# One float32 count product per tile instead of three bfloat16 products, with its weighted one-hots made on ScalarE

## The chip, the cores and the metric

The kernel runs on one core of one Trainium2 chip. The metric is the device time of one execution in microseconds (us), the median of several runs. A core has TensorE (PE, its weight loads are PEld in the profile), VectorE (DVE), ScalarE (ACT), GpSimd (POOL) and SyncE (SP), each with a program of its own; they meet at semaphores. The profile adds 16 DMA engines.

## What is computed

A graph layer block on 6250 nodes of 256 features and 206250 weighted edges, sorted by destination, then a mixture-of-experts block of eight experts (the second half, which the change does not touch):

```
norm = edge_weight * rsqrt(deg_out[src] * deg_in[dst] + EPS)
def gcn_layer(x, W, b):                    # twice: W6, b6 and W7, b7
    msg = (x @ W)[src] * norm[:, None]
    return relu(segment_sum(msg, dst) + b)
x = x + gcn_layer(gcn_layer(layernorm(x))) @ Wp + bp
x = x + experts(layernorm(x))              # top 2 of 8
```

## The kernel before

**Two ways to sum the edges.** The edges lie in tiles of 128. The first 720 tiles are summed by dense products: for each chunk of 30 tiles an adjacency matrix of 49 blocks of 128 sources (width 135, float32) is built in `adj`, two buffers in turn, and then applied to the whole feature table with 49 products of 128x257 (`apply_step`, L1933). The other tiles go in groups of 8: POOL gathers the source rows by indirect DMA (`gathers`, L873, a ring of four groups, refilled when the group's sums are done), DVE makes their selection matrices (`next_matrix`, L1199 to L1210), PE sums them (`sums`, L1953) and joins pairs of groups (`combine`, L1965).

**Layer 1's loop** runs over the 720 tiles; layer 2 loads the finished chunks from memory again. In iteration t each engine does its part, in the order of the code:

- PE (`build_tile`): waits until tile t has been added, builds tile t+2 into one of two PSUM banks (`ps_b`), applies about two blocks of the chunk before (26 of 30 iterations have such a step), and at 8 of 60 iterations does a group's sums.
- DVE: `add_tile(t)` adds the built 128x343 counts into the chunk's window, at an offset that it reads into registers ten tiles at a time (`tile_offsets`, L1177). Then `tile_one_hots(t+3)` makes three one-hots for a tile ahead (rings of three): `ohk` of the source-and-destination key (343 wide), `ohl` of the source's low bits (128 wide), and `parts[0]`, the same times the weight's first bfloat16 part. Then, at 8 of 60 iterations, `next_matrix`.
- ACT: `tile_parts(t+3)` waits for those one-hots and makes the other two parts from `ohl` (L1632, two activations). Behind them in the same queue stand the copies of sums (L1614, L1621) and the zeroing of used windows (`zero_chunk`, L1624, four pieces a chunk).

The weight of an edge is split into three bfloat16 parts (`w3f`), so a tile's count matrix is the sum of three bfloat16 products of 128x128 by 128x343, all in one PSUM bank (L1925). A PE product waits for `onehot_made` and `parts_made`, a DVE addition for `built`, and a build for `added` of two tiles before. After 30 tiles SP stores the chunk; a chunk's first addition waits until the last piece of its buffer has been zeroed.

Of the kernel before, what the change touches and what calls it, by code (L numbers as in the profile page):

```python
# [6 lines left out]
BF16 = mybir.dt.bfloat16  # L7
# [15 lines left out]
OH_RING = 3  # L23
# [30 lines left out]
def ceil_div(a, b):  # L54
    return -(-a // b)
# [21 lines left out]
def gnn_moe_kernel(nc, A):  # L77
# [10 lines left out]
    FULL, REM = NG // GPI, NG % GPI * TG // DU  # L88
    NPAIR = ceil_div(N, PT * P)
# [22 lines left out]
    with ExitStack() as ctx:  # L112
# [76 lines left out]
        OHK_W = OH_RING * (KEYS + 1) // 2  # L189
        PART_W = OH_RING * 3 * P // 2  # L190
        CM_W = 2 * P
        OHL_W = OH_RING * P // 2
# [5 lines left out]
        arena = sb("arena", [P, GAT_W + OHK_W + PART_W + CM_W + OHL_W + OHG_W + XP_W + A_W + SC_W])  # L198
        o_ohk = GAT_W
        o_part = o_ohk + OHK_W  # L200
        o_cm = o_part + PART_W
        o_ohl = o_cm + CM_W
        o_ohg = o_ohl + OHL_W
# [11 lines left out]

        ohk = area(o_ohk, OHK_W).bitcast(BF16).rearrange("p (r n) -> p r n", r=OH_RING)[:, :, 0:KEYS]
        parts = area(o_part, PART_W).bitcast(BF16).rearrange("p (r i n) -> p r i n", r=OH_RING, i=3)
        ohl = area(o_ohl, OHL_W).bitcast(BF16).rearrange("p (r n) -> p r n", r=OH_RING)
# [4 lines left out]
        w3f = area(o_sc + 2 * DTX, 3 * DTX).rearrange("p (i t) -> p i t", i=3)  # L223
# [174 lines left out]
        onehot_made, parts_made, built, added = (sem(n) for n in ("onehot_made", "parts_made", "built", "added"))  # L398
# [537 lines left out]
        def _(dve):  # L936
# [652 lines left out]
        def _(act):  # L1589
# [227 lines left out]
            with act.If(bad < 1):  # L1817
                act.wait_ge(late_used, 1)
                for t in range(OH_RING):
                    tile_parts(t)  # L1820
# [489 lines left out]
```

## Time and profile before

| | |
|---|---|
| three runs | 3930.61, 3961.45, 3961.46 us; median 3961.45 |
| the profiled execution | 3957.03 us, its span 3955.2 us |
| layer 1's loop (first to last addition) | 382.2 to 1821.8 us of the span |
| PE busy, whole span | 2887.4 us (73%) |
| DVE, ACT, POOL busy | 1911.8, 1312.2, 2000.1 us |

A group's row gives its line, engine, names and shape, its count, then busy time and mean ns of one, then the idle time of the engine just before it and what ended it. Ends of matmuls are modelled; "remote" and "issue" stand where the profile names no releaser. Lines are those of the kernel before.

### The profile page before, as it was taken

To read this page: it belongs to the slowest core of one execution; us is meant where nothing else is said; L and a number is where in the kernel's file an instruction comes from. 1 tells how busy PE (TensorE), PEld (TensorE's weight loads), DVE (VectorE), ACT (ScalarE), POOL (GpSimd) and SP (SyncE) were. 2 spreads that over 40 slices of the span, in tenths; PEclk is the share of its full clock that TensorE was granted. 3 is DMA by queue.
4 is the path that set the end of the run, shared out by engine and by line. 5 is a ranking of instruction groups with operands and counts; after the bars stand their busy time and mean duration, and the time that the engine had idled before them with its cause. 6 is when DMAs were issued, how large, how long until landed. Compare 5 with 4: busy or idle time off the path is not lost. (4 is left out here: it accounts for less than half of the span.)

```text
span 3955.2 us, 54880 instructions
## 1 busy us (share of the span) xinstructions
PE 2887.4 (73%) x17013; PEld 2044.1 (52%) x17013; DVE 1911.8 (48%) x6562; ACT 1312.2 (33%) x3437; POOL 2000.1 (51%) x2012
## 2 busy tenths in 40 slices
PE   4574578787787777777556778778887774589995
PEld 3563245445455444454334555556555552278884
DVE  9997456666666665663210134344442444552210
ACT  5677344444444444441210000000000000045552
POOL 0001555545455455556526666666666555446763
PEclk8897799889999899998777889888888885699998
DMA  3013343444443443444634566556555546334434
GB/s 103 9 35 97 117 151 117 151 142 120 145 149 115 144 147 112 149 147 155 206 101 135 166 187 191 186 163 204 187 179 182 163 132 200 87 69 67 70 65 100
DMA packets 198573, 527.94 MB, mean 133 GB/s; under 512 B 40428, under 2 KB 128260, under 8 KB 192036
## 3 DMA queue, kind: packets, MB, share of 16 engines
q0 software_dynamic: 106176, 263.88, 26.6%
q1 hardware_dynamic: 89540, 245.64, 17.4%
q10 hardware_dynamic: 2592, 15.16, 1.0%
q8 instruction: 132, 2.16, 0.2%
q14 instruction: 133, 1.09, 0.1%
HBM read 380.37 MB, written 150.56 MB: 134 GB/s over the span
## 5 line engine op out<-in xcount | busy, mean ns | idle before, releaser
L873 POOL DMA_INDIRECT arena<-table,src_i x1792 | 1714.6, 957 | 1340.7 <-PE bank L1953 582.9
L1933 PE MATMUL bank<-arena 128*128 128x257 f32 x4704 | 1255.7, 404 | 81.9 <-issue 47.9
L1933 PEld LDWEIGHTS bank<-arena 128*128 128x128 f32 x4704 | 914.3, 203 | 293.8 <-issue 154.6
L1925 PE MATMUL bank<-arena 128*128 128x343 bf16 x2160 | 475.8, 334 | 363.7 <-DVE arena L1190 188.7
L1632 ACT ACTIVATE arena<-arena 128x128 bf16<-128x128 bf16 x1440 | 489.9, 393 | 591.8 <-DVE arena L1172 453.3
L1190 DVE TENSOR_TENSOR arena<-arena,bank 128x343 f32 x720 | 366.3, 509 | 582.4 <-remote 316.4
L1925 PEld LDWEIGHTS bank<-arena 128*128 128x128 bf16 x2160 | 188.2, 101 | 635.0 <-DVE arena L1190 362.2
L1953 PE MATMUL bank<-arena,s_all 128*32 128x257 f32 x3584 | 340.0, 432 | 43.5 <-issue 26.7
L1614 ACT COPY zs<-bank 128x257 f32<-128x257 f32 x112 | 41.0, 366 | 669.0 <-remote 549.6
L897 POOL DMA_INDIRECT acc<-arena x105 | 177.6, 1692 | 159.8 <-ACT arena L1747 134.7
L1172 DVE TENSOR_SCALAR arena<-iota_b,arena 128x128 bf16<-128x128 bf16 x720 | 235.8, 327 | 0.0
L1896 PE MATMUL bank<-arena 128*128 128x150 bf16 x1616 | 149.5, 253 | 110.7 <-DVE arena L1029 80.9
L1170 DVE TENSOR_SCALAR arena<-iota_key,arena 128x343 bf16<-128x343 bf16 x720 | 227.8, 316 | 0.0
L1953 PEld LDWEIGHTS bank<-arena,s_all 128*32 128x32 f32 x3584 | 132.9, 119 | 168.5 <-issue 104.4
L2140 PE MATMUL bank<-arena 128*128 x840 | 201.4, 383 | 14.5 <-ACT arena L1747 14.4
L2131 PE MATMUL bank<-arena 128*128 128x128 f32 x1680 | 210.8, 279 | 0.6 <-issue 0.6
L1442 DVE COPY arena<-arena 128x1024 f32 x105 | 74.9, 722 | 269.3 <-PE bank L2131 200.9
L2131 PEld LDWEIGHTS bank<-arena 128*128 128x128 f32 x1680 | 201.9, 197 | 1.0 <-issue 0.9
L1896 PEld LDWEIGHTS bank<-arena 128*128 128x128 bf16 x1616 | 129.8, 108 | 132.1 <-DVE arena L1029 112.4
L1171 DVE TENSOR_SCALAR arena<-iota_b,arena 128x128 bf16<-128x128 bf16 x720 | 185.8, 258 | 0.0
L864 POOL PARTITION_ALL_REDUCE bad_all<-bad_f x1 | 0.4, 381 | 357.3 <-DVE bad_f L1162 357.3
L1624 ACT COPY arena<-zero 128x2160 f32<-128x2160 f32 (+1 forms) x96 | 149.8, 1563 | 85.5 <-remote 68.2
(240 smaller groups left out, 3075.9 us busy)
## 6 DMA issues: line engine op xcount, KB each, us to landing
chunks<-arena SPq DMA_DIRECT2D x24, 3307.5 KB
arena<-chunks SPq DMA_DIRECT2D x22, 3307.5 KB
arena<-table,src_i POOLq DMA_INDIRECT x1792
zsum<-zc SPq DMA_DIRECT2D x112, 128.5 KB
zrow<-zsum SPq DMA_DIRECT2D x50, 257.0 KB
arena<-in_W ACTq DMA_DIRECT2D x16, 512.0 KB
arena<-chunks ACTq DMA_DIRECT2D x2, 3307.5 KB
rows_x<-arena SPq DMA_DIRECT2D x25, 264.0 KB
```

What stands on the lines that cost most here:

```text
L873: pool.indirect_dma_start(gat[:, r, j, :], None, table[L], bass.IndirectOffsetOnAxis(ap=src_i[:, col:col + 1], axis=0)).then_inc(gathered[ ...
L1170: dve.tensor_scalar(ohk[:, r], iota_key[:, 0:KEYS], key[:, t:t + 1], None, ALU.is_equal)
L1171: dve.tensor_scalar(ohl[:, r], iota_b[:, :], lo_f[:, t:t + 1], None, ALU.is_equal)
L1172: dve.tensor_scalar(parts[:, r, 0], iota_b[:, :], lo_f[:, t:t + 1], w3f[:, 0, t:t + 1], ALU.is_equal, ALU.mult).then_inc(onehot_made, 1)
L1190: dve.tensor_tensor(win, win, ps_b[t % 2].rearrange("p (h w) -> p h w", w=TW), ALU.add).then_inc(added, 1)
L1632: last = act.activation(parts[:, r, i], ohl[:, r], ACT.Copy, scale=w3f[:, i, t:t + 1])
L1896: last = pe.matmul(ps_do, oh_lo[:, r, j // TI, :, j % TI], whi[:, r, j // TI, :, :, j % TI].rearrange("p i n -> p (i n)"), start=False, st ...
L1925: last = pe.matmul(ps_b[t % 2], parts[:, t % OH_RING, i], ohk[:, t % OH_RING], start=(i == 0), stop=(i == 2))
L1933: last = pe.matmul(ps_ap, adj[:, c % 2, h, 0:P], xp[:, h], start=(h == 0), stop=(h == XB_ALL - 1))
L1953: last = pe.matmul(ps_seg[q * WIN:(q + 1) * WIN, :], s_mat[:, r, q * HQ + j], gat[:, r, q * HQ + j], start=(j == 0 and not second), stop=( ...
L2131: last = pe.matmul(ps_h[j % 2][:, c], w1_e[:, j % W1_RING, k, c * P:(c + 1) * P], xeT[:, j % 2, k], start=(k == 0), stop=(k == KD - 1))
L2140: last = pe.matmul(ps_y, hs[:, j % 2, c], w2_of(e, c), start=(c == 0), stop=(c == HC - 1))
```

## The change

Per tile, PE makes one product of float32 operands. ACT alone makes the weighted one-hot, in two activations: `Square(lo - i)`, then `Relu(w - w * square)`, which is w where i equals lo and 0 elsewhere; its ring `ohw` has six tiles, its squares two buffers, and it no longer waits for DVE. DVE makes only the key's one-hot, now float32 out of the same bfloat16 counter, in a ring of four. `ohl`, `parts` and `w3f` go.

```diff
-OH_RING = 3
+OH_RING = 4
+OHW_RING = 6
...
             def tile_one_hots(t):
                 r = t % OH_RING
-                dve.tensor_scalar(ohk[:, r], iota_key[:, 0:KEYS], key[:, t:t + 1], None, ALU.is_equal)
-                dve.tensor_scalar(ohl[:, r], iota_b[:, :], lo_f[:, t:t + 1], None, ALU.is_equal)
-                dve.tensor_scalar(parts[:, r, 0], iota_b[:, :], lo_f[:, t:t + 1], w3f[:, 0, t:t + 1], ALU.is_equal,
-                                  ALU.mult).then_inc(onehot_made, 1)
+                dve.tensor_scalar(ohk[:, r], iota_key[:, 0:KEYS], key[:, t:t + 1], None, ALU.is_equal
+                                  ).then_inc(onehot_made, 1)
...
-            def tile_parts(t):
-                r = t % OH_RING
-                act.wait_ge(onehot_made, t + 1)
-                for i in (1, 2):
-                    last = act.activation(parts[:, r, i], ohl[:, r], ACT.Copy, scale=w3f[:, i, t:t + 1])
-                last.then_inc(parts_made, 1)
+            def square_of(t):
+                if t > 1:
+                    act.wait_ge(ohw_made, t - 1)
+                act.activation(squares[:, t % 2], iota_f[:, :], ACT.Square, scale=-1.0, bias=lo_f[:, t:t + 1]
+                               ).then_inc(squares_ready, 1)
+            def weighted_one_hot(t):
+                act.wait_ge(squares_ready, DEGREE_UNITS + t + 1)
+                if t >= OHW_RING:
+                    act.wait_ge(built, t - OHW_RING + 1)
+                act.activation(ohw[:, t % OHW_RING], squares[:, t % 2], ACT.Relu, scale=neg_w[:, t:t + 1],
+                               bias=w_sb[:, t:t + 1]).then_inc(ohw_made, 1)
...
                 for it in range(LOOP_GROUPS // GPI):
                     for u in range(2 * CT):
                         c, step = chunk_slot(it, u)
-                        if it * 2 * CT + u + OH_RING < DT:
-                            tile_parts(it * 2 * CT + u + OH_RING)
+                        t = it * 2 * CT + u + OHW_RING
+                        if t + 1 < DT:
+                            square_of(t + 1)
+                        if t < DT:
+                            weighted_one_hot(t)
...
                 pe.wait_ge(onehot_made, t + 1)
-                pe.wait_ge(parts_made, t + 1)
-                for i in range(3):
-                    last = pe.matmul(ps_b[t % 2], parts[:, t % OH_RING, i], ohk[:, t % OH_RING], start=(i == 0),
-                                     stop=(i == 2))
-                last.then_inc(built, 1)
+                pe.wait_ge(ohw_made, t + 1)
+                pe.matmul(ps_b[t % 2], ohw[:, t % OHW_RING], ohk[:, t % OH_RING], start=True, stop=True
+                          ).then_inc(built, 1)
```

Before the loop ACT zeroes the first buffer, then makes the first six weighted one-hots and the square of the seventh (before: three tiles' parts, then the zeroing). The scalars that ACT prepares are now the negated weights and the low bits (before: three weight parts and the low bits).

On DVE, around one reading of ten offsets (L1177, now L1174) behind a group's matrices (L1199 to L1210, now L1196 to L1207), there stood, with L1190 (now L1187) the addition:

```order
L1190 TENSOR_TENSOR arena<-arena,bank 128x49x7
L1170 TENSOR_SCALAR arena<-iota_key,arena 128x343
L1171 TENSOR_SCALAR arena<-iota_b,arena 128x128
L1172 TENSOR_SCALAR arena<-iota_b,arena 128x128
L1199 TENSOR_TENSOR arena<-iota_f,rel 128x256
L1205 TENSOR_SCALAR arena<-iota_f,ccol 128x128
L1210 TENSOR_TENSOR s_all<-arena,w_sb 128x256
L1177 TENSOR_LOAD off_i
L1190 ISA
L1190 TENSOR_TENSOR arena<-arena,bank 128x49x7
```

and at the same place there stand now:

```order
L1187 TENSOR_TENSOR arena<-arena,bank 128x49x7
L1169 TENSOR_SCALAR arena<-iota_key,arena 128x343
L1196 TENSOR_TENSOR arena<-iota_f,rel 128x256
L1202 TENSOR_SCALAR arena<-iota_f,ccol 128x128
L1207 TENSOR_TENSOR s_all<-arena,w_sb 128x256
L1174 TENSOR_LOAD off_i
L1187 ISA
L1187 TENSOR_TENSOR arena<-arena,bank 128x49x7
```

Two one-hots are gone between an addition and what follows it; the reading of offsets has not moved. On ACT, at the end of a chunk, with the two last pieces of zeroing (L1624, now L1621) and the copy of a chunk's rows (L1641, now L1645), there stood:

```order
L1621 COPY zc<-bank 128x257
L1632 ACTIVATE arena<-arena 128x128 x2
L1624 COPY arena<-zero 128x1755
L1632 ACTIVATE arena<-arena 128x128 x4
L1624 COPY arena<-zero 128x540
L1641 COPY zcd<-bank 128x257
```

and now, with L1628 the square and L1636 the weighted one-hot:

```order
L1618 COPY zc<-bank 128x257
L1628 ACTIVATE arena<-iota_f,arena 128x128
L1636 ACTIVATE arena<-arena,w_sb 128x128
L1621 COPY arena<-zero 128x1755
L1628 ACTIVATE arena<-iota_f,arena 128x128
L1636 ACTIVATE arena<-arena,w_sb 128x128
L1628 ACTIVATE arena<-iota_f,arena 128x128
L1636 ACTIVATE arena<-arena,w_sb 128x128
L1621 COPY arena<-zero 128x540
L1645 COPY zcd<-bank 128x257
```

Two activations a tile stand where two stood, but those ahead of a piece of zeroing belong to tiles three places further on.

## Rows read from the trace of the kernel before

**Rows 1.** Windows by stage: us, busy time (instructions) by engine, granted clock, DMA

```profile
core 0: us, PE busy (x) PEld busy (x) DVE busy (x) ACT busy (x) POOL busy (x), PEclk, DMA share, GB/s
375.00:530.00 155.00, 85.82 (x435) 44.17 (x436) 74.72 (x275) 62.75 (x149) 92.22 (x96) 0.74 0.40 116
530.00:1823.00 1293.00, 1021.54 (x5764) 641.04 (x5768) 789.18 (x2842) 595.26 (x1504) 676.42 (x704) 0.93 0.44 136
```

**Rows 2.** Groups of instructions in the loop, 530 to 1823 us

```profile
L1933 PE MATMUL bank<-arena 128*128 128x257 f32 x2156 | 577.2, 389 | 0.1
L1632 ACT ACTIVATE arena<-arena 128x128 bf16<-128x128 bf16 x1310 | 446.1, 393 | 525.5 <-DVE arena L1172 423.2 <-issue 100.0
L1925 PE MATMUL bank<-arena 128*128 128x343 bf16 x1968 | 425.3, 329 | 263.1 <-DVE arena L1190 155.6 <-ACT arena L1632 49.7 <-issue 40.9
L1190 DVE TENSOR_TENSOR arena<-arena,bank 128x343 f32 x657 | 334.3, 509 | 502.3 <-remote 271.2 <-PE bank L1925 141.6 <-issue 46.3
```

**Rows 3.** Waits of PE in the same stretch: us in total, times, longest

```profile
PE bank L1925 <- DVE arena L1190: 155.6, 105, 3.8
PE bank L1925 <- ACT arena L1632: 49.7, 53, 3.1
PE bank L1925 <- issue: 40.9, 37, 3.9
PE bank L1925 <- DVE arena L1172: 13.7, 7, 2.6
```

**Rows 4.** Timeline of PE where it does not wait: start, length, instruction

```profile
1003.51 0.61 PE L1925 MATMUL bank<-arena 128*128 128x343 bf16 x3
1003.96 1.03 PE L1933 MATMUL bank<-arena 128*128 128x257 f32 x4
1004.83 0.60 PE L1925 MATMUL bank<-arena 128*128 128x343 bf16 x3
1005.27 1.03 PE L1933 MATMUL bank<-arena 128*128 128x257 f32 x4
```

**Rows 5.** Timeline of ACT around a piece of zeroing

```profile
1019.33 1.99 ACT L1624 COPY arena<-zero 128x2160 f32<-128x2160 f32 x1
1021.22 1.86 ACT L1632 ACTIVATE arena<-arena 128x128 bf16<-128x128 bf16 x6
```

**Rows 6.** Timeline of PE around the same place

```profile
1019.30 1.03 PE L1933 MATMUL bank<-arena 128*128 128x257 f32 x4
1022.06 0.60 PE L1925 MATMUL bank<-arena 128*128 128x343 bf16 x3 [1.73 <-issue]
...
1026.60 0.61 PE L1925 MATMUL bank<-arena 128*128 128x343 bf16 x3 [1.77 <-DVE arena L1190]
```

**Rows 7.** Timeline of DVE, the additions around the same place

```profile
1020.33 0.51 DVE L1190 TENSOR_TENSOR arena<-arena,bank 128x343 f32 x1 [0.96 <-PE bank L1925]
...
1026.03 0.51 DVE L1190 TENSOR_TENSOR arena<-arena,bank 128x343 f32 x1 [4.58 <-remote]
```

**Rows 8.** Timeline of POOL: the last gather of a group, the first of the next

```profile
1023.22 0.95 POOL L873 DMA_INDIRECT arena<-table,src_i  x1 [0.30 <-issue]
1029.39 1.04 POOL L873 DMA_INDIRECT arena<-table,src_i  x1 [5.22 <-PE bank L1953]
```

**Rows 9.** Timeline of DVE, one tile at its own pace

```profile
1015.10 0.51 DVE L1190 TENSOR_TENSOR arena<-arena,bank 128x343 f32 x1
1015.52 0.31 DVE L1170 TENSOR_SCALAR arena<-iota_key,arena 128x343 bf16<-128x343 bf16 x1
1015.74 0.25 DVE L1171 TENSOR_SCALAR arena<-iota_b,arena 128x128 bf16<-128x128 bf16 x1
1015.90 0.31 DVE L1172 TENSOR_SCALAR arena<-iota_b,arena 128x128 bf16<-128x128 bf16 x1
1016.13 0.51 DVE L1190 TENSOR_TENSOR arena<-arena,bank 128x343 f32 x1
```

**Rows 10.** One line, L1177: count, duration ns min/median/max, first and last start us

```profile
L1177 DVEq TENSOR_LOAD <-off_i x72: 1061/1888/6255, 373.1 to 1800.7; - x72
```

**Rows 11.** Groups by shape, whole span: the nearest rows to the new instructions

```profile
L1205 DVE TENSOR_SCALAR arena<-iota_f,ccol 128x128 f32<-128x128 f32 x112 | 32.7, 292 | 198.4 <-PE bank L1965 124.5 <-remote 73.8
L1594 ACT ACTIVATE arena<-iota_f,rel 128x128 bf16<-128x128 f32 x404 | 132.7, 427 | 40.4 <-PE bank L1896 40.0
L1730 ACT ACTIVATE arena<-bank,cols 128x128 f32<-128x128 f32 x210 | 84.3, 456 | 29.0 <-issue 22.1 <-PE bank L2121 6.8
```

More of the change, by code:

```diff
@@ L197, in gnn_moe_kernel @@
         SC_W = 5 * DTX
-        arena = sb("arena", [P, GAT_W + OHK_W + PART_W + CM_W + OHL_W + OHG_W + XP_W + A_W + SC_W])
+        arena = sb("arena", [P, GAT_W + OHK_W + CM_W + OHG_W + XP_W + A_W + SC_W])
         o_ohk = GAT_W
[L200 to L203, printed above, removed]
+        o_cm = o_ohk + OHK_W
+        o_ohg = o_cm + CM_W
         o_xp = o_ohg + OHG_W
@@ L213, in gnn_moe_kernel @@
         cm = area(o_cm, CM_W).rearrange("p (r n) -> p r n", r=2)
-        ohk = area(o_ohk, OHK_W).bitcast(BF16).rearrange("p (r n) -> p r n", r=OH_RING)[:, :, 0:KEYS]
-        parts = area(o_part, PART_W).bitcast(BF16).rearrange("p (r i n) -> p r i n", r=OH_RING, i=3)
-        ohl = area(o_ohl, OHL_W).bitcast(BF16).rearrange("p (r n) -> p r n", r=OH_RING)
+        ohk = area(o_ohk, OHK_W).rearrange("p (r n) -> p r n", r=OH_RING)[:, :, 0:KEYS]
         xp = area(o_xp, XP_W).rearrange("p (h n) -> p h n", h=XB_ALL)
@@ L222, in gnn_moe_kernel @@
         lo_f = area(o_sc + DTX, DTX)
-        w3f = area(o_sc + 2 * DTX, 3 * DTX).rearrange("p (i t) -> p i t", i=3)
+        unread = area(o_sc + 2 * DTX, E8)
+        neg_w = area(o_sc + 2 * DTX, DTX)
+        ohw = area(o_sc + 3 * DTX, OHW_RING * P).rearrange("p (r n) -> p r n", r=OHW_RING)
+        squares = area(o_sc + 3 * DTX + OHW_RING * P, 2 * P).rearrange("p (a n) -> p a n", a=2)
         HIST = DRING * DU
@@ L396, in gnn_moe_kernel @@
         table_in = sems("table_in", 2)
-        onehot_made, parts_made, built, added = (sem(n) for n in ("onehot_made", "parts_made", "built", "added"))
+        onehot_made, ohw_made, built, added = (sem(n) for n in ("onehot_made", "ohw_made", "built", "added"))
         zeroed, chunk_stored = sem("zeroed"), sem("chunk_stored")
@@ L1779, in scalars @@
             def scalars():
-                used = w3f.rearrange("p i t -> p (i t)")[:, 0:E8]
-                act.activation(used, w_sb[:, :], ACT.Relu, scale=-1.0, accum_out=bad_f[:, 4:5]).then_inc(act_checked, 1)
+                act.activation(unread, w_sb[:, :], ACT.Relu, scale=-1.0, accum_out=bad_f[:, 4:5]).then_inc(act_checked, 1)
                 act.wait_ge(act_checked, 1)
-                act.activation(used, w_sb[:, :], ACT.Relu, scale=1.0 / HUGE_EW, bias=minus_one[:, 0:1],
+                act.activation(unread, w_sb[:, :], ACT.Relu, scale=1.0 / HUGE_EW, bias=minus_one[:, 0:1],
                                accum_out=bad_f[:, 5:6]).then_inc(act_checked, 1)
                 act.wait_ge(act_checked, 2)
-                act.copy(lo_f, src_lo[:, 0:DT])
-                act.wait_ge(part_made, 3)
-                act.copy(w3f.rearrange("p i (k t) -> p i k t", t=TI), w3[:, :, 0:DT // TI]).then_inc(scalars_made, 1)
+                act.activation(neg_w, w_sb[:, 0:DT], ACT.Copy, scale=-1.0)
+                act.copy(lo_f, src_lo[:, 0:DT]).then_inc(scalars_made, 1)
             def degree_iteration(it, load, pairs):
@@ L1818, in _ @@
                 act.wait_ge(late_used, 1)
-                for t in range(OH_RING):
-                    tile_parts(t)
                 for i in range(SLICES):
                     zero_chunk(0, *slice_bounds(i))
+                act.wait_ge(scalars_made, 1)
+                square_of(0)
+                for t in range(OHW_RING):
+                    square_of(t + 1)
+                    weighted_one_hot(t)
                 for it in range(LOOP_GROUPS // GPI):
```

7 lines of the change are left out of this document (4 added, 3 removed).

## The prediction

> **What bounds the kernel now.** The change touches only layer 1's loop, so I began with the windows by stage [rows 1]: the loop's main stretch, 530 to 1823 us, takes 1293.0 us, and PE is busy in 1021.54 of them (79%), DVE in 61%, ACT in 46%, POOL in 52%. PE is the nearest to its limit, and some 271 us are not used. The group of the additions has 657 tiles there [rows 2], so a tile takes 1.97 us. In the first 155 us of the loop PE is busy for only 55%; there the loop starts without a chunk to apply, and POOL's gathers (92.22 us in 155) set much of the pace.
>
> Next, PE's own pace. Where PE waits for nothing [rows 4], one tile takes from 1003.51 to 1004.83 us, 1.32 us: 0.45 for the three bfloat16 products (1003.51 to 1003.96), 0.87 for four instructions of the apply step, which are two float32 products, since each float32 product stands in the trace as two instructions (0.217 us each for 257 columns). The apply steps, sums and joins come on top at other places.
>
> Last, why PE stands still. PE's idle time ahead of the builds is 263.1 us [rows 2]. By the waits [rows 3], 155.6 us of it end with a DVE addition (105 times), 49.7 with ACT's parts, 13.7 with DVE's one-hot and 40.9 with nothing that the profile names. The last three, 104.3 us, I read as one chain, one-hots on DVE, then parts on ACT, then the build. The reader sees it in one place: ACT is held by a piece of zeroing of 1.99 us and then makes parts for three tiles in one run from 1021.22 on [rows 5], and PE, done with its products of 1019.30, starts the next build only at 1022.06, with "issue" as the releaser [rows 6].
>
> The waits for additions have two sources. One is the reading of ten offsets into registers, 1.06 us or more, 1.89 in the median [rows 10], which stands on DVE ahead of every tenth addition. The other is stranger: the build that PE starts at 1022.06 takes 0.60 us, yet its addition starts only at 1026.03, after 4.58 us of idle time with "remote" as the releaser [rows 6, 7]. POOL issues the last of a group's eight gathers at 1023.22 and then is idle [rows 8], so the build's completion seems to reach DVE only when those gathers land. Such waits are 271.2 us on DVE [rows 2]. PE rides over a part of each, as it may run two tiles ahead.
>
> **The change, part by part.** All is summed against the profiled execution's 3957.03 us (its span is 3955.2).
>
> *PE's products.* Removed: 0.45 us a tile. Added: one float32 product of 343 columns, two instructions of 0.217 x 343/257 = 0.29, so 0.58. That is +0.13 to +0.14 us a tile; I take 0.14. The builds ran partly at the lower clock: their mean is 329 ns [rows 2], against about 0.31 in the timeline (0.60 for three that start 0.145 apart, [rows 4]), so I add 10%. For the 657 tiles of the main stretch: 0.14 x 1.1 x 657 = **+101 us**. In the first 155 us PE has 45% to spare, and I count nothing there; without that cover it would be 63 more tiles x 0.15 = +9.
>
> *ACT's hand-off.* The builds no longer wait for a chain through DVE, and ACT's ring holds six tiles: when ACT stands in iteration t, the build beside it needs tile t+2 while ACT makes t+6. Four tiles of 1.97 us are 7.9 us of cover, which is more than a piece of zeroing (1.99). So the 104.3 us go, as far as PE then does not meet the next late addition sooner. Nothing to all of it is possible; I take 80%, since three kinds of wait alternate along the loop: **-83 us**.
>
> *ACT's own time.* Before, two activations of about 0.31 us a tile [rows 5]. After, a square with one pointer operand, like the row of 427 ns, and a Relu with two, like the row of 456 ns [rows 11]; the square has to wait for the Relu just ahead of it, so little overlaps: 0.69 to 0.93 us. With four pieces of zeroing a chunk, at most 0.27 us a tile, ACT needs 1.2 us of a tile's 1.97: it has room, and costs nothing. Queued behind its waits for `built` stand the copies of sums, for which PE's joins wait, but the build waited for is one that PE made two iterations before.
>
> *DVE's one-hots.* One tile at DVE's own pace takes 1.03 us: 0.42 addition, 0.22, 0.16 and 0.23 for the one-hots [rows 9]. Two of them, 0.39 us, go. The third becomes float32 out of bfloat16, which no row shows. Below stands its own bfloat16 row, 0.31; above the addition of the same 343 elements out of PSUM, 0.51. Going from 128 bfloat16 (0.25, [rows 9]) to 128 float32 elements (0.292, [rows 11]) costs 0.04, for 343 elements 0.11, so I take 0.40 and a DVE tile of 0.73 us, 0.30 less; by the bounds 0.39 to 0.19 less. Where PE applies, its 1.3 us a tile hide DVE anyway. But at each chunk's end four iterations have no apply step, and PE needs only 0.45 (then 0.58) us: there DVE's pace is the loop's. 22 chunk ends x 4 x 0.30 = 26 us; some of these ends wait for zeroing instead, so **-20 us** (all of them at the bounds: -17 and -34).
>
> The row nearest to this instruction is the bfloat16 one. The Trainium skill's page "VectorE: DVE Perf Modes", section "The perf-mode tier table", speaks against the float32 one-hot: a tensor-scalar operation runs at four elements a cycle in bfloat16 and two in float32. By my estimate from that page the 343 columns cost 89 ns more, which would give 26 us at the chunk ends where the bfloat16 row gives 34; no run here shows it.
>
> *Late additions.* The reading of offsets stays, ahead of the same additions, but it is reached 0.30 us sooner in 66 of these tiles: 20 us at most, I take **-8 us**. And since PE may be two tiles ahead, each of the 105 waits for an addition is up to two longer builds shorter, 2 x 0.14 us: up to 29, I take **-22 us**. This is added work that falls into time in which PE would have stood still. The 4.58 us of a held completion itself stay.
>
> *The clock.* The granted share was 0.93 in the main stretch and 0.74 where PE was busy for 55% [rows 1]. With fewer gaps I take **-10 us**; nothing is possible, and 7% of 1293, 90 us, is the most.
>
> Sum: +101 - 83 - 20 - 8 - 22 - 10 = **-42 us**, 3915 us for the profiled execution. The profiled time stands 4 us under the median of the runs, 3961.45, of which one is 31 us lower; I leave the forecast at the profiled level, 3914.
>
> **The rivals.**
> *The wait moves* (nearly no change). PE no longer waits for ACT, arrives sooner at the next held completion and stands there instead. For it speaks that the additions already end more of PE's waits than ACT does [rows 3], and that POOL starts a group only when sums are done [rows 8], so the holds come with PE's own progress. Half of the hand-off's gain gone, and none from the clock: +101 - 52 - 15 - 4 - 18 = +12, 3969 us.
>
> *PE becomes the bound* (slower). Each build costs more and PE, at 79%, is the fullest engine. If the waits for additions do not shrink at all and only the 49.7 us that the profile puts down to ACT come back, the sum is +101 - 50 - 10 = +41, 3998; with ACT's chain late as well, after the pieces of zeroing, up to +80, 4037. It decides from the point where the waits give back less than 61 us of the 101: then the kernel is slower by over 1%. Against it: 104.3 us hang on the chain that the change cuts.
>
> *A steady PE* (much faster). If the ring of six lets PE run through, the whole 104 go, half of the 155.6 us for additions, 34 at the chunk ends, and with few gaps 30 us of the clock: 101 - 104 - 78 - 34 - 30 = -145, 3812 us. The Trainium skill's page "TensorE: Matmul & The Clock Gate", section "Why this matters for your kernels", asks for a TensorE stream without idle gaps to keep the full clock. The trace agrees, with 0.93 against 0.74.
>
> **How the numbers follow.** About 1% (40 us) is what a measurement of this kernel can tell from no change, as its own runs lie up to 31 us apart. Forecast 0.45 (own range 3885 to 3940, three fifths of it over 1% faster), the wait moves 0.23 (3945 to 3985), PE the bound 0.17 (3985 to 4040, nearly all over 1% slower from 3997 on), a steady PE 0.15 (3800 to 3885). Faster by over 1%: 0.27 + 0.15 = 0.42; slower by over 1%: 0.15; within 1%: the rest, 0.43. The range, 3845 to 3998, leaves out some 0.07 below and 0.12 above.
>
> **What would show it.** Right: the build's group has 1440 instructions, two a tile 0.29 us apart; PE's waits for ACT's line are nearly gone; the one-hot takes about 0.40 us and DVE's own pace is near 0.73; ACT is busy for about 60% of the loop without PE waiting for it; the additions still show long "remote" waits that end with a group's gathers. Wrong, if the waits for additions grow by what those for ACT lose, if the one-hot takes 0.5 us or more, or if the loop's stretch stays near 1440 us from the first to the last addition.

## The result and the profile after

The changed kernel takes 3850.06 us (median of ten runs, 3832.79 to 3860.00), the kernel before 3944.48 us beside it (ten runs, 3930.61 to 3961.46): a ratio of 0.9759, 95% interval 0.9736 to 0.9782, or 94 us less. The forecast was 42 us less; the result lies inside the range, on the faster side: outside the forecast's own 3885 to 3940 and in the band that was given to "a steady PE" (3800 to 3885, chance 0.15).

The profiled execution has a span of 3856.6 us. From the first to the last addition it takes 379.5 to 1723.5 us, 1344.0 us where it took 1439.6: those 95.6 us are nearly all of the 98.6 between the two profiled spans, and what follows the last addition takes 2133 us in both. The windows by stage, as in [rows 1]:

```profile
core 0: us, PE busy (x) PEld busy (x) DVE busy (x) ACT busy (x) POOL busy (x), PEclk, DMA share, GB/s
375.00:530.00 155.00, 101.91 (x396) 54.66 (x397) 61.47 (x154) 74.25 (x165) 94.11 (x98) 0.76 0.41 121
530.00:1724.00 1194.00, 1058.27 (x5071) 720.38 (x5069) 607.36 (x1523) 680.55 (x1488) 675.65 (x703) 0.96 0.47 146
```

The groups of the loop, 530 to 1724 us, beside [rows 2] (L1939 applies, L1932 is the product, L1187 the addition, L1169 the key one-hot, L1628 and L1636 ScalarE's square and Relu):

```profile
L1939 PE MATMUL bank<-arena 128*128 128x257 f32 x2154 | 563.1, 381 | 0.0
L1932 PE MATMUL bank<-arena 128*128 128x343 f32 x1307 | 522.3, 487 | 134.1 <-DVE arena L1187 132.9 <-issue 1.0
L1187 DVE TENSOR_TENSOR arena<-arena,bank 128x343 f32 x654 | 334.2, 511 | 585.6 <-PE bank L1932 240.7 <-remote 199.3 <-issue 84.0
L1636 ACT ACTIVATE arena<-arena,w_sb 128x128 f32<-128x128 f32 x648 | 313.9, 484 | 207.8 <-PE bank L1932 118.8 <-remote 56.6 <-ACT arena L1628 21.1
L1169 DVE TENSOR_SCALAR arena<-iota_key,arena 128x343 f32<-128x343 bf16 x650 | 268.1, 413 | 0.0
L1628 ACT ACTIVATE arena<-iota_f,arena 128x128 f32<-128x128 f32 x646 | 259.4, 402 | 15.9
```

And the waits of PE there, beside [rows 3]:

```profile
PE bank L1932 <- DVE arena L1187: 132.9, 77, 4.7
PE bank L1932 <- issue: 1.0, 1, 1.0
```

PE's idle time in this stretch fell from 1293.00 - 1021.54 = 271.5 us to 1194.00 - 1058.27 = 135.7, by 136 us; its busy time rose by only 36.7 us. The waits for ACT are gone, those for additions are 23 us shorter, and the clock is 0.96 instead of 0.93.

The page does not show what paces the loop. The timelines do. POOL of the changed kernel: the first and the last gather of one group, then the first of the next two groups (in brackets the idle time before it and its releaser; rows between them are left out at the dots):

```profile
978.82 0.94 POOL L872 DMA_INDIRECT arena<-table,src_i  x1 [2.03 <-PE bank L1959]
...
987.74 0.95 POOL L872 DMA_INDIRECT arena<-table,src_i  x1 [0.31 <-issue]
990.84 0.94 POOL L872 DMA_INDIRECT arena<-table,src_i  x1 [2.16 <-PE bank L1959]
...
1002.84 0.94 POOL L872 DMA_INDIRECT arena<-table,src_i  x1 [2.17 <-PE bank L1959]
```

PE and then DVE around the end of the same group:

```profile
985.75 0.74 PE L1932 MATMUL bank<-arena 128*128 128x343 f32 x2
986.33 1.03 PE L1939 MATMUL bank<-arena 128*128 128x257 f32 x4
987.20 0.74 PE L1932 MATMUL bank<-arena 128*128 128x343 f32 x2
987.77 1.03 PE L1939 MATMUL bank<-arena 128*128 128x257 f32 x4
988.74 1.08 PE L1959 MATMUL bank<-arena,s_all 128*32 128x257 f32 x16
991.08 0.84 PE L1932 MATMUL bank<-arena 128*128 128x343 f32 x2 [1.27 <-DVE arena L1187]
```

```profile
990.51 0.51 DVE L1187 TENSOR_TENSOR arena<-arena,bank 128x343 f32 x1 [3.44 <-remote]
```

A group's eight gathers are issued from 978.82 to 988.69. The build of 985.75 ended near 986.5, but its addition starts at 990.51; the sums ended at 989.82, but the gathers that they release start at 990.84. Both come 1.8 and 2.2 us after the last gather's issue ended, together. The semaphore records of this trace have the build's signal at 990.31 and that of the sums at 990.58, and the last steps of the gathers' landing from 990.15 to 990.50. PE's signals are held and let through when the group's gathers have landed, so the next group starts 12.0 us after this one. Where PE has finished the group's tiles and its sums by then, as here, the group takes 12 us whatever PE's work was. Where it has not, as in [rows 7] and [rows 8], the rest of the tiles follow after the release and the group takes longer, often 15 us or more. (The Trainium skill, "Perfetto Trace Analysis", section "DMA Instruction — SWDGE (GPSIMD)", says that the end of such an instruction in a profile is the end of its descriptor generation, not of the transfer. The trace agrees: what waits for the landing goes on about 2 us after that end.)

So I counted, in POOL's timeline, the time from one group's first gather to the next group's, for groups 16 to 95 (79 intervals). Before: 35 of at most 12.2 us, 3 up to 14, 27 up to 17 (mean 15.7), 14 longer (mean 20.4, at the wider spacing of groups), in sum 1167.7 us. After: 53, 5, 11 and 10, in sum 1079.7: 88 of the 95.6 us. The gain is 18 more groups that end with their gathers. They stand at two places: eight groups come in every 60 tiles, and the medians of their eight intervals were 12.0, 16.6, 12.1, 21.4, 12.1, 15.0, 12.1 and 16.1 us and are now 11.9, 12.0, 12.4, 20.5, 12.0, 12.0, 12.0 and 16.4. The table gives the same count for the experiments.

| kernel | ratio to before | up to 12.2 / 14 / 17 / longer | late PE signals, us |
|---|---|---|---|
| before | 1 | 35 / 3 / 27 / 14 | 520 |
| the change | 0.9759 | 53 / 5 / 11 / 10 | 448 |
| e5, the change | 0.9732 | 59 / 4 / 7 / 9 | 361 |
| e15, the change | 0.9734 | 49 / 9 / 11 / 10 | 432 |
| e9, old hand-off, new product | 0.9775 | 39 / 18 / 12 / 10 | 357 |
| e1, three short products | 0.9844 | 49 / 6 / 14 / 10 | 639 |
| e13, four short products | 1.0053 | 11 / 22 / 32 / 14 | 552 |
| e14, half-width product | 0.9682 | 52 / 5 / 12 / 10 | 629 |
| e12, one short product | 0.9472 | 69 / 0 / 9 / 1 | 736 |
| e2, VectorE's work back | 0.9800 | 51 / 11 / 7 / 10 | 405 |
| e3, ring of three and wait | 0.9817 | 53 / 14 / 3 / 9 | 265 |
| e4, VectorE makes both | 0.9612 | 66 / 3 / 0 / 10 | 264 |
| e6, four banks | 0.9631 | 68 / 1 / 1 / 9 | 343 |
| e7, paced gathers | 0.9719 | 58 / 5 / 7 / 9 | 361 |
| e8, both e4 and e6 | 0.9524 | 66 / 3 / 10 / 0 | 284 |
| e10, three short products, four banks | 0.9706 | 37 / 24 / 8 / 10 | 819 |
| e11, half the gathers | 0.9309 | 68 / 1 / 10 / 0 | 57 |
| e16, VectorE makes both, four banks, one short product | 0.9445 | 66 / 1 / 10 / 2 | 1127 |

The last column adds up, from 530 to 1600 us, how late those PE signals are that come more than 0.4 us after the modelled end of their matmul (each is taken with the last matmul of its semaphore that had ended, so where two are held the sum is too low). No signal of ACT or DVE in that stretch of any of these kernels is. Neither column alone gives the time. e16 has the most lateness and is among the fastest. e9 has only four intervals more at 12.2 us than the kernel before: its 79 intervals shrink from 1167.7 to 1104.7 us because longer ones became shorter, and 18 now take 12.2 to 14 us. What pays is the sum of the intervals, not the count at the shortest value alone. Rows of different chips compare only roughly, and on the chip of e1 to e8 there is no trace of the kernel before.

### The profile page after: what moved, and what is told of

The parts are those of the page before. It is cut to its first block and busy times, and to the rows that moved or that the text cites. A ratio compares the mean times of both kernels' runs of the same rounds, so it can differ in the third digit from the quotient of the medians.

```text
span 3856.6 us, 52713 instructions
## 1 busy us (share of the span) xinstructions
PE 2942.4 (76%) x16293; PEld 2137.4 (55%) x16293; DVE 1719.0 (45%) x5122; ACT 1411.0 (37%) x3437; POOL 1998.9 (52%) x2012
## 5 line engine op out<-in xcount | busy, mean ns | idle before, releaser
L1939 PE MATMUL bank<-arena 128*128 128x257 f32 x4704 | 1247.0, 402 | 90.3 <-ACT zcd L1645 46.4
L1939 PEld LDWEIGHTS bank<-arena 128*128 128x128 f32 x4704 | 932.9, 201 | 391.4 <-issue 167.1
L1932 PE MATMUL bank<-arena 128*128 128x343 f32 x1440 | 587.7, 497 | 221.5 <-DVE arena L1187 159.1
L1187 DVE TENSOR_TENSOR arena<-arena,bank 128x343 f32 x720 | 367.8, 511 | 680.5 <-remote 263.7
L1932 PEld LDWEIGHTS bank<-arena 128*128 128x128 f32 x1440 | 268.4, 200 | 372.6 <-DVE arena L1187 245.9
L1636 ACT ACTIVATE arena<-arena,w_sb 128x128 f32<-128x128 f32 x720 | 348.7, 484 | 240.7 <-PE bank L1932 123.0
L1959 PE MATMUL bank<-arena,s_all 128*32 128x257 f32 x3584 | 317.5, 421 | 27.1 <-DMA arena<-table,src_i 14.8
L1169 DVE TENSOR_SCALAR arena<-iota_key,arena 128x343 f32<-128x343 bf16 x720 | 297.1, 413 | 0.0
L1628 ACT ACTIVATE arena<-iota_f,arena 128x128 f32<-128x128 f32 x720 | 289.0, 402 | 20.1 <-remote 2.0
L2146 PE MATMUL bank<-arena 128*128 x840 | 202.0, 384 | 16.1 <-ACT arena L1751 16.1
L1904 PEld LDWEIGHTS bank<-arena 128*128 128x128 bf16 x1616 | 130.7, 108 | 131.1 <-DVE arena L1028 109.6
L2137 PEld LDWEIGHTS bank<-arena 128*128 128x128 f32 x1680 | 202.8, 197 | 1.0 <-issue 1.0
L1621 ACT COPY arena<-zero 128x2160 f32<-128x2160 f32 (+1 forms) x96 | 149.8, 1563 | 137.1 <-remote 89.1
L2146 PEld LDWEIGHTS bank<-arena 128*128 128x128 f32 x840 | 152.4, 191 | 36.3 <-issue 19.5
```

Source lines behind the costliest of these rows:

```text
L1187: dve.tensor_tensor(win, win, ps_b[t % 2].rearrange("p (h w) -> p h w", w=TW), ALU.add).then_inc(added, 1)
L1628: act.activation(squares[:, t % 2], iota_f[:, :], ACT.Square, scale=-1.0, bias=lo_f[:, t:t + 1]).then_inc(squares_ready, 1)
L1636: act.activation(ohw[:, t % OHW_RING], squares[:, t % 2], ACT.Relu, scale=neg_w[:, t:t + 1], bias=w_sb[:, t:t + 1]).then_inc(ohw_made, 1)
L1904: last = pe.matmul(ps_do, oh_lo[:, r, j // TI, :, j % TI], whi[:, r, j // TI, :, :, j % TI].rearrange("p i n -> p (i n)"), start=False, st ...
L1932: pe.matmul(ps_b[t % 2], ohw[:, t % OHW_RING], ohk[:, t % OH_RING], start=True, stop=True).then_inc(built, 1)
L1939: last = pe.matmul(ps_ap, adj[:, c % 2, h, 0:P], xp[:, h], start=(h == 0), stop=(h == XB_ALL - 1))
```

## The experiments

The runs were made on three chips; the kernel before takes 3892 to 3898 us on that of e1 to e8, 3961 us on those of e9 to e12 and e13 to e16. Ratios are to it on the same chip. The expectations of e9 to e12 are in us of the chip of e1 to e8, so their results are put on that chip below, by their ratios and 3895 us.

**e1: the old products on the new hand-off** (ohw becomes bfloat16 as ohk does).

```diff
-        ohk = area(o_ohk, OHK_W).rearrange("p (r n) -> p r n", r=OH_RING)[:, :, 0:KEYS]
+        ohk = area(o_ohk, OHK_W // 2).bitcast(BF16).rearrange("p (r n) -> p r n", r=OH_RING)[:, :, 0:KEYS]
...
-                pe.matmul(ps_b[t % 2], ohw[:, t % OHW_RING], ohk[:, t % OH_RING], start=True, stop=True
-                          ).then_inc(built, 1)
+                for i in range(3):
+                    last = pe.matmul(ps_b[t % 2], ohw[:, t % OHW_RING], ohk[:, t % OH_RING], start=(i == 0),
+                                     stop=(i == 2))
+                last.then_inc(built, 1)
```

> The changed kernel, but with the count product made as before: three bfloat16 products a tile, here of one and the same pair of bfloat16 one-hots (so the weights are rounded and counted three times: the output is another). ScalarE's squares and its ring of six stay. Theories: (A) the change gained by cutting ScalarE's hand-off and pays for its longer product in place: then the short products give that price back, 0.10 to 0.14 us for each of 657 tiles, so 3750 to 3790 us by the profile's 3858. (B) the gain is VectorE's lighter work: it is lighter still here, so about 3840. (C) the longer product lies in time in which TensorE would have stood still: about 3850, as the change.

3834.96 us, ratio 0.9844 (0.9821 to 0.9868). The change on the same chip (e5) takes 3788.03, 0.9732 (0.9695 to 0.9769). So the short products give nothing back: the kernel with less work for PE is 47 us slower. (A) falls, and so does (B); (C) held that they would make no difference. PE's waits (530 to 1718 us, after e5's of 530 to 1669):

```profile
PE bank L1932 <- DVE arena L1187: 79.5, 57, 4.5
```

```profile
PE bank L1933 <- DVE arena L1187: 170.2, 102, 6.2
```

PE stands for the additions, 91 us more than in e5.

**e2: VectorE's two one-hots put back, unread.**

```diff
+                dve.tensor_scalar(idle[:, r, 0], iota_b[:, :], lo_f[:, t:t + 1], None, ALU.is_equal)
+                dve.tensor_scalar(idle[:, r, 1], iota_b[:, :], lo_f[:, t:t + 1], neg_w[:, t:t + 1], ALU.is_equal,
+                                  ALU.mult).then_inc(onehot_made, 1)
```

> The changed kernel with VectorE's two removed one-hots of 128 columns put back, written into tiles that nothing reads. The chain to ScalarE stays cut. (A) costs only at the chunk ends, where VectorE sets the pace: 88 iterations of 0.39 us at most, so 20 to 35 us, 3870 to 3885. (B) the gain of 94 us is mostly lost: 3920 to 3945. (C) 3855 to 3885, as (A).

3821.22 us, ratio 0.9800 (0.9754 to 0.9845): 33 us over e5, as (A) said of the chunk ends (the intervals of e2 and e5 overlap a little, and its four runs lie between 3805 and 3843).

**e3: rings of three, and ScalarE waits for VectorE.**

```diff
-OH_RING = 4
-OHW_RING = 6
+OH_RING = 3
+OHW_RING = 3
...
+                act.wait_ge(onehot_made, t + 1)
```

> The changed kernel with the old hand-off: rings of three for both one-hots instead of four and six, and ScalarE waits for VectorE's one-hot of the tile before it makes the weighted one. Products and VectorE's work stay as changed. (A) and (C) the waits of TensorE for ScalarE come back, some 80 to 100 us: 3930 to 3960, and more if ScalarE's longer 0.89 us a tile is now in the chain (up to 4010). (B) about 3855.

3824.00 us, ratio 0.9817 (0.9758 to 0.9876), 36 us over e5, with intervals that overlap a little, where (A) and (C) wanted 80 or more. Of the 36 us between the two profiled executions only 13 lie in the loop (1301.5 and 1288.4 us from the first to the last addition); the others come after it, where the edit changes nothing. The wait is there again, but small (530 to 1681 us):

```profile
PE bank L1933 <- DVE arena L1187: 40.7, 40, 3.1
PE bank L1933 <- issue: 25.2, 41, 2.3
PE bank L1933 <- ACT arena L1637: 17.2, 17, 1.7
```

The waits for additions went down from e5's 79.5 us as it came, and all of PE's waits ahead of the builds add up to 91 us in both kernels: what PE loses at ACT it does not lose at the held signals.

**e4: VectorE makes both one-hots, ScalarE none.**

```diff
+                dve.tensor_scalar(ohw[:, r], iota_b[:, :], lo_f[:, t:t + 1], w_sb[:, t:t + 1], ALU.is_equal,
+                                  ALU.mult).then_inc(onehot_made, 1)
...
-                            square_of(t + 1)
-                            weighted_one_hot(t)
```

> The changed kernel with the weighted one-hot made by VectorE, one tensor_scalar of 128 columns into float32, in the ring of four; ScalarE makes nothing for the tiles. (A) TensorE has no wait for ScalarE here either; VectorE has 0.2 to 0.3 us a tile more, which counts at the chunk ends: 20 to 25 us, 3870 to 3885. (B) VectorE's tile is back near its 1.0 us: 3920 or more. A third reading, that ScalarE's 680 us of busy time in the loop delay its own copies and zeroing, gives a time below the change's, 3800 to 3840.

3741.55 us, ratio 0.9612 (0.9594 to 0.9631), 46 us under e5: the third reading. 66 of 79 intervals are at 12 us, 59 in e5. That ACT, freed of the tiles, does its copies and zeroing sooner is argued from this, and was not tried by itself. For it speaks that in the changed kernel ACT's Relu (L1636) stands 118.8 us for PE's builds, with those copies behind it in the queue.

**e5 to e8: the change again, four banks, paced gathers, VectorE with four banks.** e6 lets PE build four tiles ahead of the additions:

```diff
-        ps_b = [bank[i][:, 0:KEYS] for i in (3, 4)]
+        ps_b = [bank[i][:, 0:KEYS] for i in (3, 4, 5, 6)]
...
-                        if t + 2 < DT:
+                        if t + 4 < DT:
                             pe.wait_ge(added, t + 1)
-                            build_tile(t + 2)
+                            build_tile(t + 4)
```

> The changed kernel itself, for a profile and a time on the chip of the next three kernels: 0.97 to 0.985 of the kernel before, by the first measurement.

> The changed kernel with four PSUM banks for the counts instead of two, so that TensorE may build four tiles ahead of the additions (rings of five and seven one-hots instead of four and six). In every group of eight gathers the trace shows a stretch, from 5 to 8 us after the first gather until 11.6 us after it, in which no TensorE signal gets through. (D) this stretch sets the pace, through the 131 us of waits for additions that it makes: four builds outlast it, most of the 131 us go, 80 to 120 us faster than the change. (E) the waits move, to the next signal that is held (the sums' signal, on which the next gathers start): within 20 us of the change.

e5 3788.03 us. e6 3755.13, ratio 0.9631 (0.9600 to 0.9661): 33 us under e5, between (D) and (E). On this chip e5 itself waits only 79.5 us for additions, and e6 41.1. 68 groups of 79 are now at 12 us; what PE would gain over that, it would have to wait for the gathers.

e7 makes each gather of a group wait for an addition or so:

```diff
+                    if j and L == 0 and RING <= n < LOOP_GROUPS:
+                        it, slot = divmod(n - RING, GPI)
+                        pool.wait_ge(added, min(DT, it * 2 * CT + group_at(it)[slot] + 2 + j * 3 // 4))
```

> The changed kernel, but in the loop the second to eighth gather of a group each wait for one more addition or so (0.75 of a tile a gather) instead of being issued back to back. (D1) the stretch without signals comes from the backlog of gathers in flight: it shortens, the waits for additions fall from 131 us to under 60, 50 to 90 us faster than the change. (D2) it lasts as long as any gather is in flight: it gets longer, and so does the kernel, by 50 us or more. (F) it has nothing to do with gathers: no change, within 15 us.

3785.45 us, ratio 0.9719 (0.9687 to 0.9751), as e5, but it tests nothing: the gathers stayed back to back, since by the release of a group the additions had come that far.

```profile
977.05 0.95 POOL L875 DMA_INDIRECT arena<-table,src_i  x1 [2.08 <-PE bank L1962]
978.30 0.95 POOL L875 DMA_INDIRECT arena<-table,src_i  x1 [0.31 <-DVE arena L1190]
979.56 0.95 POOL L875 DMA_INDIRECT arena<-table,src_i  x1 [0.30 <-issue]
```

e8 is e4 with the four banks of e6.

> The kernel in which VectorE makes both one-hots, with four PSUM banks for the counts as in the run before (ring of five). With two banks TensorE waited 61 us between 530 and 1680 us, 36 of it for additions. (D) these 36 us and some of the rest go: 30 to 50 us faster than with two banks, 0.948 to 0.955 of the kernel before. (E) the groups of gathers, 11.8 us from one start to the next in that run, set the pace: no faster than with two banks, 0.958 to 0.965.

3719.36 us, ratio 0.9524 (0.9482 to 0.9565): (D) by the ratio, though only 22 us under e4 by the times. It computes what the change computes, and is 69 us faster than e5. No interval is over 17 us any more, and between 530 and 1588 us PE is busy for 1019.20 of 1058 us, at a clock of 0.99.

**e9: the new product on the old hand-off.** VectorE's three one-hots, two Copies on ScalarE that wait for them, rings of three; one float32 product.

```diff
+                dve.tensor_scalar(ohl[:, r, 0], iota_b[:, :], lo_f[:, t:t + 1], None, ALU.is_equal)
+                dve.tensor_scalar(ohl[:, r, 1], iota_b[:, :], lo_f[:, t:t + 1], w_sb[:, t:t + 1], ALU.is_equal,
+                                  ALU.mult).then_inc(onehot_made, 1)
...
+                act.wait_ge(onehot_made, t + 1)
+                act.activation(ohw[:, t % OHW_RING], ohl[:, t % OH_RING, 0], ACT.Copy, scale=w_sb[:, t:t + 1])
+                act.activation(spare[:, t % OHW_RING], ohl[:, t % OH_RING, 0], ACT.Copy, scale=w_sb[:, t:t + 1]
+                               ).then_inc(ohw_made, 1)
```

> The new product with the old hand-off: VectorE makes a float32 key one-hot and two bfloat16 ones of 128 columns as before, ScalarE waits for them and makes the weighted one-hot by two Copy activations from the bfloat16 one (the second goes to a tile that nothing reads), all rings are of three; one float32 product. Against the kernel before only the product and the 0.1 us longer key one-hot differ. On the chip of the last runs the kernel before takes 3895 us. (A) the product costs its 0.13 to 0.14 us a tile in place: 3950 to 3990. (C) it lies in waits: 3880 to 3910. (G) the longer product itself gains, as the short ones lost 47 us beside the cut chain: 3840 to 3870.

3872.68 us beside 3961.12, ratio 0.9775 (0.9745 to 0.9805): 88 us faster than before. On the chip of the expectation that would be 3807 us, beyond (G). The product alone brings nearly all of the change's gain, with ACT's chain and its waits still there (530 to 1746 us):

```profile
530.00:1746.00 1216.00, 1074.74 (x5077) 709.58 (x5076) 855.33 (x2828) 594.20 (x1498) 681.90 (x704) 0.97 0.47 143
```

```profile
PE bank L1923 <- DVE arena L1190: 69.3, 60, 4.3
PE bank L1923 <- ACT arena L1631: 41.9, 43, 2.5
PE bank L1923 <- issue: 27.3, 35, 2.9
```

PE's idle time is 1216.00 - 1074.74 = 141 us, nearly the change's 136 without any wait for ACT. Those 41.9 us are therefore not what the change's gain is made of.

**e10: three short products with four banks** (e1's edit on e6).

> The kernel with four PSUM banks, but with three bfloat16 products in place of the float32 one (of one pair of bfloat16 one-hots: the output is another). With two banks the short products were 47 us slower than the long one. (D) it is the stretches without signals that make short products useless, and four banks carry TensorE over them: now the short ones are faster than the long one's 3755 us, by up to 101 us: 3660 to 3740. (G) the short products are slower in themselves (clock, or longer stretches without signals): 3770 to 3810.

3840.17 us, ratio 0.9706 (0.9678 to 0.9734); e6 has 0.9631. Four banks do not turn the order of short and long products round; late signals rise to 819 us. (D)'s second half falls: the ratio would be 3781 us on the chip of the expectation, as (G).

**e11: half the gathers.**

```diff
-                for j in range(TG):
+                for j in range(0, TG, 2 if L == 0 and RING <= n < LOOP_GROUPS else 1):
```

> The changed kernel with every second gather of the loop's groups 4 to 95 left out (the sums then read old rows in those places: the output is another). (D) the stretch without signals ends where the gathers land, so some 5 us earlier, and is shorter: of the waits for additions, 78 us between 530 and 1600 us, less than 25 are left, 60 to 110 us faster than the change: 3680 to 3730. (F) the stretches have nothing to do with gathers: within 15 us of 3788.

3681.46 us, ratio 0.9309 (0.9285 to 0.9333), 3626 us on the chip of the expectation: (D), and more. The late signals shrink to 57 us (58 signals), the waits for additions to 33.4 (not under 25, as (D) had it), and PE runs at a granted clock of 1.00:

```profile
530.00:1552.00 1022.00, 988.11 (x4932) 688.00 (x4930) 581.43 (x1481) 658.55 (x1453) 345.94 (x355) 1.00 0.37 124
```

```profile
964.68 0.94 POOL L872 DMA_INDIRECT arena<-table,src_i  x1 [6.27 <-PE bank L1959]
...
968.54 0.95 POOL L872 DMA_INDIRECT arena<-table,src_i  x1 [0.30 <-issue]
980.80 0.94 POOL L872 DMA_INDIRECT arena<-table,src_i  x1 [11.31 <-PE bank L1959]
```

Here POOL waits for PE, 11.3 us, and PE is 97% busy: with the gathers out of the way the loop goes by PE's own work. The run has its own control. Up to 1507 us, with groups of four gathers, no signal is held: the 41 late ones there all come 0.44 us after the sums' modelled end. From 1507.38 on the groups have eight gathers again (the first and last of that group, then the first of the next):

```profile
1507.38 0.94 POOL L872 DMA_INDIRECT arena<-table,src_i  x1 [7.67 <-PE bank L1959]
...
1516.58 0.95 POOL L872 DMA_INDIRECT arena<-table,src_i  x1 [0.31 <-issue]
1519.26 0.94 POOL L872 DMA_INDIRECT arena<-table,src_i  x1 [1.74 <-PE bank L1959]
```

At once a build's signal comes 2.38 us late, at 1518.79, and the next group starts 11.9 us after this one. The held signals hang on the gathers: eight in a row bring them, four do not.

**e12: one short product.** e1 with a single product, the weights rounded to bfloat16.

> The changed kernel with a single bfloat16 product of 343 columns a tile (the output is another): TensorE has 0.43 us a tile less to do than in the change, 0.30 us less than with three. (A) it counts in place: 3788 - 0.43 x 657 = 3505, or 3640 from the run with three. (D) TensorE stands in the held stretches instead: 3740 to 3850.

3747.77 us, ratio 0.9472 (0.9449 to 0.9494). 0.43 us a tile less than the change would be 282 us over 657 tiles; at the change's 0.973 to 0.976, some 3855 to 3866 us on this chip, about 110 us came. The rest stands as waits (530 to 1611 us):

```profile
PE bank L1932 <- DVE arena L1187: 192.9, 118, 5.4
PE bank L1932 <- issue: 61.8, 29, 4.3
```

69 of 79 groups are at 12 us. On the chip of the expectation the ratio would be 3689 us, between (A)'s 3640 and (D)'s 3740: part of what the product got shorter shows in the time, most of it does not.

**e13 and e14: short products as long as the long one, and a long one made short**, with the change beside them (e15). e13 is e1 with range(4); e14:

```diff
-                pe.matmul(ps_b[t % 2], ohw[:, t % OHW_RING], ohk[:, t % OH_RING], start=True, stop=True
+                n = KEYS if t < 4 else KEYS // 2 + 1
+                pe.matmul(ps_b[t % 2][:, 0:n], ohw[:, t % OHW_RING], ohk[:, t % OH_RING, 0:n], start=True, stop=True
```

> The changed kernel with four bfloat16 products a tile (of one pair of bfloat16 one-hots: the output is another), 0.58 us by the old rows, as long as the one float32 product. With three it took 0.984 of the kernel before, the change 0.973 to 0.976. Between 530 and 1600 us the TensorE signals that come over 0.4 us late add up to 640 us with three short products and 360 to 450 us with the long one. (G1) bfloat16 operands lengthen the held stretches: late signals stay above 550 us, and the time is 0.984 to 1.005. (G2) it is TensorE's time a tile that counts, a slower TensorE runs into the stretches later: late signals near 400 us, 0.970 to 0.978, as the change.

> The changed kernel with the float32 product cut to 172 of the 343 columns after the first four tiles (the other half of the bank keeps old counts: the output is another): 0.29 us a tile less on TensorE, which is then as short as two bfloat16 products. One bfloat16 product, 0.15 us, took 0.947. (G1) float32 operands keep the held stretches short: late signals below 450 us, 0.925 to 0.945. (G2) a faster TensorE runs into the stretches sooner: late signals above 550 us, 0.945 to 0.965.

> The changed kernel on the chip of the other runs of this call, as their base: 0.970 to 0.979.

e13 3975.63 us, 1.0053 (1.0023 to 1.0083). e14 3836.20, 0.9682 (0.9637 to 0.9728). e15 3853.16, 0.9734 (0.9687 to 0.9782). The loops' windows of e13, e14 and e15, in this order:

```profile
530.00:1849.00 1319.00, 1102.71 (x6414) 714.67 (x6412) 546.86 (x1530) 685.88 (x1497) 667.65 (x704) 0.94 0.44 134
```

```profile
530.00:1716.00 1186.00, 945.81 (x5059) 700.70 (x5058) 593.08 (x1521) 678.45 (x1487) 670.50 (x698) 0.89 0.48 146
```

```profile
530.00:1725.00 1195.00, 1064.29 (x5067) 722.86 (x5065) 605.55 (x1520) 680.56 (x1486) 675.12 (x702) 0.95 0.48 145
```

e14 takes 118.5 us of work from PE and the stretch gets 9 us shorter: the waits for additions, 126.1 us in e15 (first line), are 214.1 in e14 (second):

```profile
PE bank L1932 <- DVE arena L1187: 126.1, 77, 5.4
```

```profile
PE bank L1933 <- DVE arena L1187: 214.1, 111, 6.5
```

The narrower product saves more than those 118.5 us, 0.29 us in each of some 650 tiles, but the granted clock fell from 0.95 to 0.89 with it, so the rest of PE's work took longer. This is the plainest sign that the float32 product's length is not paid in place. But bfloat16 products are paid: one, three and four of them take 0.9472, 0.9844 and 1.0053, 1.9 to 2.1% for each of the last three, where a product's own 0.15 us over 720 tiles would be 108 us or 2.7%. On that line the change's 0.9734 stands at 2.4 short products, although its product keeps PE as long as four. (These kernels also write both one-hots in bfloat16, so the product is not all that sets them apart from the change.) Neither reading covers this: by (G1) e14 should keep late signals few, and they add up to 629 us; by (G2) e13 should run like the change.

**e16: VectorE makes both one-hots in bfloat16 (weights rounded), four banks, one short product.**

> VectorE makes both one-hots, in bfloat16 (the weights are rounded), four PSUM banks, one bfloat16 product. One short product alone took 0.947, VectorE's one-hots with four banks 0.952. If the gathers set the pace, 11.8 us from one group's start to the next's release and 96 groups, the loop cannot take less than some 1133 us, 100 less than the 1211 us of the kernel with four banks: 0.925 to 0.945. If the gains add up beyond that, the groups of gathers are not what sets the pace: 0.90 to 0.92.

3743.00 us, ratio 0.9445 (0.9399 to 0.9491). This is the first reading, at the edge of its range. PE's clear saving over e8 (0.43 us a tile) is worth 0.8%, on another chip and with intervals that overlap: 66 of 79 intervals between groups stand at 11.8 us in the mean. The gathers are the pace that is left.

## Why the prediction missed its size

**PE's products: the step that failed.** "For the 657 tiles of the main stretch: 0.14 x 1.1 x 657 = +101 us". The length was right (0.58 us between starts), and so was the added work: the builds' own group went from 425.3 to 522.3 us, by 97. The price was not: PE's whole busy time rose by 36.7 us, and the product alone, on the old hand-off, made the kernel 88 us faster (e9). It went wrong in taking PE's time as paid wherever PE stands at 79%. In a group that ends with its gathers, work up to the release is free; e14 shows it in the other direction.

**ACT's hand-off: right in the profile, wrong in the price.** The waits for ACT went from 49.7 us to none, and PE's idle time fell by 136 us where the terms said 133 (83 + 20 + 8 + 22). But e9 keeps 41.9 us of such waits and is 0.2 to 0.4% slower than the change, which is within the intervals, and e3 puts the ring of three with its wait at 36 us, not 83, of which 13 lie in the loop. PE that is not held by ACT arrives sooner at the held signals: "the wait moves", as that rival had it, for most of this term.

**DVE's one-hots: right in length, near in price.** The key one-hot takes 413 ns (0.40 predicted). The two removed, 0.39 us at 88 places or 34 us by the prediction, are worth 33 us by e2; in the term of 20 the longer key one-hot is taken off. But e9, which carries both of them and the old hand-off, is only some 6 to 17 us slower than the change, so 33 is rather too much. In the loop of before the bfloat16 one-hot takes 317 ns; the 96 ns more agree with the 89 estimated from the Trainium skill's "VectorE: DVE Perf Modes", section "The perf-mode tier table".

**ACT's own time: right in length, wrong at "costs nothing".** 402 and 484 ns, 0.89 us a tile (0.69 to 0.93 predicted), busy for 57% of the loop. But with this work on DVE the kernel is 46 us faster (e4), so the term that the sum leaves out is not nothing. Why was not tried by itself.

**Late additions: right as a reading, not as a term.** Their waits fell by 23 us (30 predicted), but e1, e12 and e14 show that they take up most of what else PE is spared.

**The clock: too small.** 0.96 for 0.93: 7% of 1293 is 90.5 us, 4% of 1194 is 47.8, so some 43 us of PE's busy time against 10 predicted. The apply products show 17 us of it (2156 x (389 - 381) ns), and the busy time of the sums fell by 22 us (143.4 to 121.8).

By the terms alone, the idle time's part was met and the busy time's (+91) missed by 54 us, which is the error of the forecast. By the experiments that match is partly chance, since busy and idle time of PE turn into each other while the groups of gathers set the pace.

"PE becomes the bound" is refuted by e14. "A steady PE" forecast 3812 and had the direction and the clock, but not this reason: 136 us of idle time are still there. The prediction's signs of being right all came (1440 instructions, no wait for ACT's line, 0.41 us for the one-hot, 57% for ACT, 199.3 us of "remote" waits), and yet its sum was wrong: they test lengths, and the error was in what a length costs.

**What is not settled** is why one float32 product of full width lets more groups end in time than bfloat16 products do. The trace shows where it happens: of PE's signals whose matmul ended 5 to 7 us after a group's first gather, 38 of 61 are late before, 51 of 60 in e13, 70 of 87 in e14, but 21 of 61 in the change, 12 of 54 in e15 and 7 of 55 in e9. The held stretch seems to begin sooner in the former. What begins it was not found. The clock is not enough: of the 124 us between the stretches of e13 and e15 only 38 are busy time of PE, at 0.94 and 0.95, and 86 are idle time. So e9 shows that the product makes the gain, and e11 that the stretches come from the gathers; how the product shortens the rounds stays open.

## What to carry to other kernels

Before pricing work on the fullest engine, look for a round trip that recurs (here eight gathers, their landing, and the signal that starts the next eight) and count its intervals: if many stand at one shortest value, work that fits in it is free, and a change is worth what it takes off the sum of the intervals. Test such a loop by taking work away (half a product, half the gathers): what does not shorten it was not its price. The share of waits by releaser tells who came last, not what would be gained without it.

## What was not expected of the hardware

While a group of gathers is landing, PE's semaphore signals come late, all together, 11.3 to 11.9 us after the group's first gather in most groups, up to 4 or 5 us after their matmul's end; in before 233 of 655 signals between 530 and 1600 us. In e11, with groups of four gathers, none is held up to 1507 us, and the first are held in the first group of eight. Signals of ACT and DVE are never over 0.4 us late in that stretch. And kernels whose products are equally long on PE are not equal in time: with four bfloat16 products of 343 columns, and bfloat16 one-hots, the kernel takes 3.2% more than with one float32 product (1.0053 and 0.9734 on one chip).
